# A transformer stack with early fusion on one core: moving the zeroing of a scratch table, c's loads, the tail bias windows and the pieces of the dense stream

### What is the reference?

```python
for i in range(L):                                   # L = 4, on layernorm(h)
    s1 = 1.0 - einsum('bhld,bhrd->bhlr', c, c) / (cn * swapaxes(cn, -1, -2)) + eye   # "COS" scores
    s2 = einsum('bhld,bhrd->bhlr', q, k) * scale                                      # "DOT" scores
    p = 0.5 * softmax(s1) + 0.5 * softmax(s2)
    attn_out = layer_norm((p @ v) @ Wo[i] + bo[i] + x, g1[i], b1[i])
    x = layer_norm(gelu(attn_out @ Wi[i] + bi[i]) @ Wo2[i] + bo2[i] + attn_out, g2[i], b2[i])
h = h + x
h = h + layer_norm((relu(ln(h) @ W1 + b1) @ W2 + b2) @ Wo + bo)
# the "tail" attention, on layernorm(h)
rel_pos = clip(rng[None, :] - rng[:, None], -16, 16) + 16
rel_scores = einsum('bhtd,tsd->bhts', q, rel_pos_emb[rel_pos])
h = h + softmax((q @ k.T + rel_scores) * scale) @ v @ out_w.T + out_b
h = h + top2_experts(layernorm(h))                   # 8 experts, fixed capacity
```

### What was edited?

It has five parts. The gaps around each norm's items in the dense stream go from 0.6 and 3.2 steps to 0.8 and 4.2. The zeroing of XD, twelve transfers issued back to back on ACT's queue at the end of P, is issued on SP's queue, four in each of three later phases at every thirtieth step. In BT the loads of c for the next phase leave the dense stream and stand behind the last unit (step 110), the two places of the windows change roles, and the first windows are loaded ten steps ahead of the phase; A0 begins with five steps without attention. The mending of ten of the twelve heads goes from DVE (six operations for a head) to POOL (six for a head, each on two tiles), at other steps. In the leads of AT and BT dense items are put back to the last multiple of six steps.

```diff
@@ -94,11 +94,11 @@
     return (cost, event)
 
 
-def norm_items(stage, shifted, space=0.6):
+def norm_items(stage, shifted, space=0.8):
 
     for pair in range(3):
         yield from (item(0, "ln_s", stage, pair), gap(space))
-    yield from (item(0, "ln_a", stage), item(0, "ln_r", stage), gap(3.2))
+    yield from (item(0, "ln_a", stage), item(0, "ln_r", stage), gap(4.2))
     for pair in range(3):
         yield from (item(0, "ln_g", stage, pair), gap(space))
     if shifted:
@@ -269,7 +269,8 @@
     yield from (item(0.6, "lg"), item(0, "lgout"), gap(1))
 
 
-FIX_AT = {32: 2, 56: 3, 96: 4, 104: 5}
+FIX_AT = {8: 2, 24: 3, 96: 4, 97: 5}
+FIX_DVE = (8, 9)
 
 
 def layer_steps():
@@ -357,17 +358,19 @@
 
 
 LOADS = [(0, "ldq", g) for g in range(NG)]
-FIX = [(n, "fix", h) for h, n in enumerate((0, 0, 3, 5))]
+XZ = 12
+FIX = [(0, "fix", h) for h in range(G)]
 ORDER = {
     "P": ((), [*start_items(0), *pre_items(0, 0, True, False)], []),
-    "A0": (layer_steps(), [*tail_post_items(1, False), *start_items(1), *pre_items(1, 2, True, True)], LOADS),
+    "A0": ([()] * 5 + layer_steps(), [*tail_post_items(1, True), *start_items(1), *pre_items(1, 2, True, True)], LOADS),
     "B": (layer_steps(), [*post_items(0, False, False), *pre_items(0, 2, True, False)], LOADS),
     "A": (layer_steps(), [*post_items(1, True, False), *pre_items(1, 2, True, True)], LOADS),
     "B3": (layer_steps(), [*post_items(0, False, False), *tail_pre_items(0, 2)], LOADS),
     "AT": (tail_steps(), [*post_items(1, True, True), *tail_pre_items(1, 2)],
-           [(-14, "win", 0), (-14, "win", 1), *[(-8 + n, *fix) for n, *fix in FIX], *LOADS]),
-    "BT": (tail_steps(), [*tail_post_items(0, True), *start_items(0), *pre_items(0, 2, True, False)],
-           [(-10, "win", 1), (0, "ldq", 0), (0, "win", 0), *LOADS[1:], *[(5 + n, *fix) for n, *fix in FIX]]),
+           [(-14, "win", 0), (-14, "win", 1), *[(-11 + n, *fix) for n, *fix in FIX], *LOADS]),
+    "BT": (tail_steps(), [*tail_post_items(0, True), *start_items(0), *pre_items(0, 2, False, False)],
+           [(-10, "win", 0), *[(-7 + n, *fix) for n, *fix in FIX], *LOADS[0:1], (0, "win", 1), *LOADS[1:],
+            *[(110, "ldc", g) for g in range(NG)]]),
     "Z": ((), [gap(5), *tail_post_items(1, False)], []),
 }
 SLOT = {"P": (None, 0), "A0": (0, 1), "B": (1, 0), "A": (0, 1), "B3": (1, 0), "AT": (0, 1), "BT": (1, 0), "Z": (None, 1)}
@@ -460,8 +463,12 @@
                 if c is None:
                     x += what
                 else:
-                    place[max(int(x), 0)].append((i, *what))
+                    lead = next((n for n, step in enumerate(steps) if any(e[0] == "unit" for e in step)), 0)
+                    n = max(int(x), 0)
+                    place[n - n % 6 if 6 <= n < lead else n].append((i, *what))
                     x += c / rate
+            for k in range(XZ // 3 if 2 <= i < 5 else 0):
+                place[20 + 30 * k].append((i, "xz", XZ // 3 * (i - 2) + k))
             for n, *what in fixed:
                 if n < 0:
                     early[at + n].append((i, *what))
@@ -518,7 +525,7 @@
                "h1out": (("h1_out", 16),), "xfout": (("xf_out", 16),), "lgout": (("lg_out", 16),),
                "ldh": (("h_in", 16),), "w_rest": (("w_rest", 80),), "w_first": (("w_first", 64),),
                "ge": (("gelu_act", 1),), "hx": (("hx_dve", 1),), "xx": (("xx_dve", 1),), "bs": (("bs_dve", 1),),
-               "ln_a": (("lnv_dve", 1),), "ln_r": (("lnr_pool", 1),), "fix": (("fix_dve", 1),),
+               "ln_a": (("lnv_dve", 1),), "ln_r": (("lnr_pool", 1),), 
                "negmax": (("neg_dve", 1),), "ct": (("chh_act", 1),), "cm": (("cm_pool", 1),),
                "cs": (("cs_pool", 1),), "cd": (("cd_dve", 1),),
                "addb": (("addb_pool", 1),)}
@@ -541,6 +548,8 @@
             self.add(i, "split_pool", 1)
         elif name == "split" and x[0] == "q" and x[2] == 0:
             self.add(i, "ab_dve", 1)
+        elif name == "fix":
+            self.add(i, "fix_dve" if x[0] in FIX_DVE else "fix_pool", 1)
         elif name == "store":
             o, m = x
             self.add(i, f"pd_{o}{m}", 64 if o == "c" else 32)
@@ -739,6 +748,7 @@
         F = sb("F", [P, 3, S], F32)
         SQT = sb("SQT", [P, NT, D], F32)
         NEWTON = sb("NEWTON", [P, 4, 2 * NT, HB], F32)
+        BAND = sb("BAND", [P, 2, WIN], F32)
         NORM2 = sb("NORM2", [P, 2 * NT, HB], F32)
         PARTS_ = sb("PARTS", [P, 4, 2, S], F16)
         PARTS = PARTS_[0:FC]
@@ -751,7 +761,11 @@
         CL, CR = CLR[:, 0], CLR[:, 1]
         DW0 = sb("DW0", [P, G, NT, WIN], F32)
         DW1 = CLR[:].rearrange("p a h t -> p (a h t)").bitcast(F32).rearrange("p (h t x) -> p h t x", h=G, t=NT)
-        window = lambda h: (DW1 if h // G == 1 else DW0[:])[:, h % G]
+
+        def window(v, h):
+
+            return (DW1 if (h // G == 1) != (v.kind == "BT") else DW0[:])[:, h % G]
+
         VROW = H * (DH + 1) + DH - 1
         VV = sb("VV", [P, 2, NT, VROW], F32)
         values = lambda s, ts, g: VV[:, s, ts, g * G * (DH + 1):(g + 1) * G * (DH + 1)].rearrange(
@@ -815,7 +829,6 @@
 
         w_once, const_ready, blk_in = sem("w_once"), sem("const_ready"), sem("blk_in")
         xd_zero = sem("xd_zero")
-        XZ = 12
         XZW = 2 * S * H * XL // (XZ * P)
         once = [(idf[:], a["ident"]), (W1T[:], a["W1T"]), (W2T[:], a["W2T"]),
                 (WoT[:], a["WoT"]), (WqkvT[:], a["WqkvT"]), (WoutT[:], a["WoutT"]), (Wg[:], a["Wg"]),
@@ -907,7 +920,7 @@
                                     queries[rows(par), pair, half * HALF:(half + 1) * HALF], start=True, stop=True)
             if v.tail:
                 for par in range(2):
-                    last = rel_window(v, window(2 * pair + par), kt, half, slot + par) or last
+                    last = rel_window(v, window(v, 2 * pair + par), kt, half, slot + par) or last
             v.inc(last, "sc_ps")
 
         def pe_av(v, n, run, kind, g, half, kt):
@@ -932,7 +945,7 @@
             if i % (8 * NT) == 0:
                 v.wait_ge(f"qk_in{pair // 2}", 16 * NRD[pair // 2])
             if v.tail and i % (4 * NT) == 0:
-                v.wait_ge("fix_dve", 2 * pair + 2)
+                v.wait_ge("fix_dve", 2) if pair == 4 else v.wait_ge("fix_pool", 2 * pair + 2 - 2 * (pair > 4))
             out = PS[:, v.bank(use), 0:HALF]
             last = v.eng.matmul(out, AQ[rows(par), pair, qt * P:(qt + 1) * P],
                                 AK[rows(par), pair, half * HALF:(half + 1) * HALF], start=True, stop=True)
@@ -942,7 +955,7 @@
                 if k1 > k0:
                     x0 = k0 - (qt * P - 32)
                     last = v.eng.matmul(out[:, k0 - half * HALF:k1 - half * HALF], idf[:],
-                                        window(2 * pair + par)[:, qt, x0:x0 + k1 - k0], start=False, stop=True,
+                                        window(v, 2 * pair + par)[:, qt, x0:x0 + k1 - k0], start=False, stop=True,
                                         skip_group_check=True)
             v.inc(last, "ring_ps")
 
@@ -1228,7 +1241,7 @@
         def fix_window(v, h):
 
 
-            w = window(h)
+            w = window(v, h)
             v.wait_ge(f"win_in{h}", 16)
             for t in range(NT):
                 ins = v.eng.scalar_tensor_tensor(out=w[:, t], in0=MASK[:], scalar=RE[:, v.attn, t, h:h + 1],
@@ -1264,7 +1277,7 @@
                 else:
                     v.inc(dve.tensor_reduce(MX[:, half, h * NT + qt:h * NT + qt + 1], src, AX.X, ALU.max),
                           "max_dve")
-            elif event == "fix":
+            elif event == "fix" and x[0] in FIX_DVE:
                 fix_window(v, *x)
             elif event == "negmax":
                 g, = x
@@ -1478,6 +1491,20 @@
                 v.wait_abs("pool_step", state["sp"])
                 v.inc(pool.tensor_tensor(low, spread, high, ALU.subtract), "split_pool")
 
+        def pool_fix(v, h):
+
+            pool = v.eng
+            w = window(v, h)
+            v.wait_ge(f"win_in{h}", 16, "bs_dve", 0)
+            for t in range(0, NT, 2):
+                v.link(pool.tensor_tensor(BAND[:], MASK[:].unsqueeze(1).broadcast_to([P, 2, WIN]),
+                                          RE[:, v.attn, t:t + 2, h:h + 1].broadcast_to([P, 2, WIN]), ALU.mult),
+                       "pool_step")
+                ins = pool.tensor_tensor(w[:, t:t + 2], w[:, t:t + 2], BAND[:], ALU.add)
+                if t + 2 < NT:
+                    v.link(ins, "pool_step")
+            v.inc(ins, "fix_pool")
+
         def pool_event(v, event, x):
             pool = v.eng
             state = v.state
@@ -1502,6 +1529,9 @@
                           "addb_pool")
             elif event == "split":
                 pool_split(v, state, *x)
+            elif event == "fix" and x[0] not in FIX_DVE:
+                v.wait_ge("fix_pool", x[0] - 2 * (x[0] > FIX_DVE[0]))
+                pool_fix(v, x[0])
             elif event == "cs":
                 pair, = x
```

(17 more changed lines are left out.)

### What did one profiled run look like?

One profiled execution on the slowest core, in us unless ns is written; L12 is line 12 of the kernel. 1 busy time (PEld: TensorE's weight loads), 2 busy tenths in 40 slices (PEclk: granted clock), 3 DMA queues, 4 the chain that ended last, 5 costly groups with the idle time before them and its releaser, 6 DMA issues. The chain is left out here.

```text
span 5467.7 us, 73023 instructions
## 1 busy us (share of the span) xinstructions
PE 4566.2 (84%) x28170; PEld 1960.0 (36%) x28170; DVE 2858.4 (52%) x7033; ACT 2369.8 (43%) x3133; POOL 951.6 (17%) x1599
## 2 busy tenths in 40 slices
PE   1388899888988889997889889988898899884885
PEld 1123333333333344543333333333333354432553
DVE  2266565565565655453655656556556664542112
ACT  0265656656656532222556565665665413021110
POOL 4120211212202020111112021121220202021111
PEclk9699999999999998877999999999999889686997
DMA  4610202202102031301121030230221302212342
GB/s 135 249 55 19 66 23 65 66 15 72 49 21 83 6 75 39 85 27 46 35 69 49 20 84 7 60 86 1 66 63 28 75 20 53 55 58 72 95 109 72
DMA packets 241375, 324.45 MB, mean 59 GB/s; under 512 B 66263, under 2 KB 220995, under 8 KB 237712
## 3 DMA queue, kind: packets, MB, share of 16 engines
q1 hardware_dynamic: 230080, 279.03, 18.6%
q10 hardware_dynamic: 4816, 31.88, 1.5%
q0 software_dynamic: 6144, 9.02, 0.8%
HBM read 187.38 MB, written 136.84 MB: 59 GB/s over the span
## 5 line engine op out<-in xcount | busy, mean ns | idle before, releaser
L1108 ACT ACTIVATE E<-PS 128x768 f32<-128x768 f32 x2592 | 2027.0, 810 | 1979.1 <-PE PS L906 1449.8
L1265 DVE TENSOR_REDUCE MX<-PS 128x1 f32<-128x384 f32 x2304 | 1186.4, 549 | 599.0 <-PE PS L937 591.3
L920 PE MATMUL PS<-E,VV 128*32 128x384 f32 x10368 | 1154.1, 517 | 1.2 <-ACT E L1108 0.6
L937 PE MATMUL PS<-AK,AQ 64*128 64x384 f16 x2880 | 772.0, 350 | 182.7 <-DVE MX L1265 96.0
L906 PE MATMUL PS<-AQ,AK 64*128 64x384 f16 x2880 | 495.7, 343 | 75.0 <-DMA AQ<-scratch_RD 47.6
L1489 POOL TENSOR_SCALAR NEWTON<-MV 128x6 f32<-128x6 f32 x54 | 12.9, 239 | 2800.7 <-DVE MV L1332 2800.7
L906 PE MATMUL PS<-CLR 64*128 64x384 f16 x2304 | 393.9, 338 | 78.6 <-DMA CLR<-scratch_PDI 66.3
L1262 DVE TENSOR_REDUCE MX<-PS 128x3 f32<-128x384 f32 x576 | 304.0, 553 | 249.5 <-PE PS L944 180.8
L906 PEld LDWEIGHTS PS<-AQ,AK 64*128 64x128 f16 x2880 | 139.1, 94 | 719.4 <-issue 352.4
L937 PEld LDWEIGHTS PS<-AK,AQ 64*128 64x128 f16 x2880 | 235.4, 97 | 405.4 <-DVE MX L1265 183.5
L1286 DVE COPY OS<-PS 128x384 f32<-128x384 f32 x216 | 119.7, 554 | 443.4 <-PE PS L920 441.8
(11 more groups left out here) (203 smaller groups left out, 4984.6 us busy)
## 6 DMA issues: line engine op xcount, KB each, us to landing
scratch_PDI<-PARTS SPq DMA_DIRECT2D x220, 288.0 KB, 3.9
CLR<-scratch_PDI SPq DMA_DIRECT2D x136, 192.0 KB, 3.6
scratch_XD<-DW ACTq DMA_DIRECT2D x12, 1914.0 KB, 30.8
DW<-scratch_XD SPq DMA_DIRECT2D x32, 576.0 KB, 6.7
AK<-scratch_PDI SPq DMA_DIRECT2D x80, 192.0 KB, 3.5
AQ<-scratch_PDI SPq DMA_DIRECT2D x80, 192.0 KB, 3.8
CLR<-scratch_PDI SPq DMA_DIRECT2D x136, 96.0 KB, 2.5
w<-in_W SPq DMA_DIRECT2D x16, 768.0 KB, 5.7
```

The source lines that it names most:

```text
L920: last = v.eng.matmul(PS[32 * j:32 * j + 32, AVB, 0:HALF], VV[:, v.attn, kt, (g * G + j) * (DH + 1):(g * G + j) * (DH + 1) + 32], half_of( ...
L937: last = v.eng.matmul(out, AQ[rows(par), pair, qt * P:(qt + 1) * P], AK[rows(par), pair, half * HALF:(half + 1) * HALF], start=True, stop= ...
L1108: v.inc(v.eng.activation(halves(exp_tile(u)), src, ACT.Exp, bias=bias, scale=scale), "e_act")
L1265: v.inc(dve.tensor_reduce(MX[:, half, h * NT + qt:h * NT + qt + 1], src, AX.X, ALU.max), "max_dve")
```

### What were the times without the change?

| what | value |
|---|---|
| time, median of 3 runs | 5476.94 us (5473.2 to 5484.48) |
| the profiled execution: time, span | 5469.53 us, 5467.7 us |
| busy share PE, DVE, ACT, POOL | 84%, 52%, 43%, 17% |
| mean granted TensorE clock | 0.908 |
| granted clock at 2300 to 2350 us (lead of the first BT), at 4700 to 4750 us (lead of the second) | 0.50, 0.50 |
| PE busy in the same two stretches of 50 us | 47.06 us, 44.81 us |
| DMA of 150 to 200 us | share 1.01, 408 GB/s |
| zeroing of XD: 12 transfers of 1914 KB on ACT's queue, median from issue to landing | 30.8 us |
| c's loads (CLR from scratch), median from issue to landing | 3.6 us (192 KB), 2.5 us (96 KB) |
| mending of the windows on DVE (line 1234), 192 records, median of one | 411 ns |

### What happened to the run time?

Faster: a run takes 2.6% less time than it did.

The changed kernel takes 5333.36 us (median of four runs, 5331.57 to 5337.51), against 5475.07 us of the kernel before: a ratio of 0.974, 95% interval 0.9723 to 0.9757, 141.7 us off. The profiled execution's span went from 5467.7 to 5332.1 us.

The account below looks back on a forecast made before the run. Where the change acts, PE was taken to be held up by in-order queues rather than its own work. Terms 52 + 46 - 8 + 15 - 20 = 85 us off gave 5392 us, range 5335 to 5432 us.

Parts of the forecast that it names:

- the cost in the tails: In the four tails, POOL's additions ahead of the products stand behind its mending: 5 us for each, 20 us back.
- The start: Between P and A0, PE waits 66.3 us for c's loads behind the zeroing; spreading the zeroing thinly takes about 52 us off.
- The wider gaps: Around each norm's items in the dense stream, the wider gaps were put at nothing.
- The end of BT: Last group's bias rows wait behind twelve loads of c, PE 23.6 us; moving the loads takes 46 us off both BT.
- The second A0's wait: Second A0 waits for its own loads, and its pieces at step 4 for the last normalisation: 8 us back.
- The leads: The 4.6 us window wait at BT's beginning goes and DVE sheds mending: 15 us off; POOL's mending gives 20 us back.
- the strongest way to the other side: POOL's mending keeps all four leads at half clock, 30 us each; with SP's queue blocked, about 5490 us; slower given 0.04.

### Why was the prediction wrong?

The kernel became 141.7 us faster (5475.07 to 5333.36), where 85 us were forecast with 5335 us as the lower bound. The main cause is that three waits behind queues that work in order are gone or shorter: the zeroing in one go ahead of the first c loads (put back alone, the kernel takes 50 us more), the norms, where by the traces DVE waits for POOL's reciprocal root with maxima behind it (their gaps put back alone: 54 us more), and c's loads ahead of the bias rows in BT (moved alone in the kernel before: 64 us off). Against them, POOL's mending and the grouping cost about 39 us, most of it in the tails (both taken back: 39 us less). 50 + 54 + 64 - 39 = 129 of 142 us; the rest lies within the intervals of these ratios, 9 to 20 us each. Where the norms' gaps were put at nothing the prediction failed first, and where the cost in the tails was put at 5 us for each it failed the other way.

- The start, 52 us forecast: right. PE's wait for c's loads went from 66.31 to 2.53 us, A0's first unit from 208.5 to 153.7 us, and putting the zeroing back costs 50 us. The first A0 ends 63 us earlier; with the zeroing put back it still ends 13 us earlier than before, so that part has another cause, which no run isolates.
- The wider gaps "at nothing": this is the step that failed. They are worth 54 us, about as much as the zeroing, and the prediction gave no reason for putting them at nothing. A norm also holds up what has nothing to do with it: DVE stands at the first scaling until POOL has the root (1.76 us at one norm, with the wide gap 0.94; over the whole kernel 85.4 us, then 39.8), the maxima behind it are late, and PE waits for their banks (6.2 us in one phase, then 5.0). Each of the twelve plain phases is 1.4 to 4.3 us shorter, 36 us in all: 22 us of PE's idle time, and 14 us of its busy time, with the same matmuls at a higher mean clock (0.97 to 0.98, against 0.95 to 0.96 with the gaps put back). Most of the rest is in the tails. That the gaps are the cause is shown; that the root's wait is the way is read from the traces, and the closer spacing of the other dense items, which wider gaps bring with them, was not tested apart.
- The end of BT, 46 us forecast for the bias rows that waited behind c's loads: the mechanism was right. Moving the loads alone in the kernel before took 64 us off by the ratio (55 to 74), 48 us off the two BT by the trace; PE's waits of 23.6 and 24.0 us are gone, and with them the granted clock of 0.50 (1.2 GHz) in the 20 us around them.
- The second A0's wait, 8 us given back: it did not come. The loads are issued at 2505.5 us, with PE's last unit; PE fills their time with transposes and products (4.07 us of products in one piece), waits 1.1 us at the longest, and starts its first unit at 2515.2 us. The phase is 8.8 us shorter, not longer.
- The leads, 15 us off for a wait at BT's beginning and for DVE's lighter load, and 20 us back, as 5 us in each of four tails for POOL's mending: too small by far on the side that gives back. The wait at BT's beginning did not go: PE waited 4.6 us, and waits 3.9 us. Before, the row names no releaser, but DVE's mending of the first two heads ended at 2289.64 us, 0.1 us ahead of PE's start; now PE waits for DVE's additions, which stand behind POOL's mending. In AT it is worse. Mending four heads on POOL took 23.7 us, as forecast (25), but the delay that it makes isn't 5 us. The windows land at 1879.5 us, 7 us ahead of AT, and the mending ends at 1903 us. These are POOL's, DVE's and PE's timelines of the changed kernel in the first AT:

```profile
1879.49 0.83 POOL L1500 TENSOR_TENSOR BAND<-MASK,RE 128x384 f32<-128x384 f32 x1 [23.77 <-DMA DW<-scratch_XD]
...
1903.14 2.89 POOL L1528 TENSOR_TENSOR XX<-XX,brow 128x384 f32<-128x384 f32 x3
```

```profile
1904.24 0.56 DVE L1312 TENSOR_TENSOR T<-PS,XX 128x384 f32<-128x384 f32 x1 [14.94 <-POOL XX L1528]
...
1919.87 5.26 DVE L1367 SCALAR_TENSOR_TENSOR A<-T,MV,brow 128x192 f32<-128x192 f32 x6
1925.06 6.01 DVE L1375 SCALAR_TENSOR_TENSOR A<-A,SD,brow 128x192 f32<-128x192 f32 x6
```

```profile
1904.94 0.48 PE L950 MATMUL PS<-AK,AQ 64*128 64x384 f16 x1 [11.11 <-DVE T L1312]
...
1929.14 1.52 PE L992 MATMUL PS<-idf,A 128*96 128x128 f32 x6 [9.79 <-DVE A L1375]
```

DVE waits 14.9 us for POOL's additions, PE 11.1 us for DVE. Then the grouping puts the whole norm, twelve operations of DVE, and the transposes that need it at neighbouring groups of steps: DVE does the twelve in a row, at over double their length while POOL mends the next heads, and PE waits 9.8 us more. With PE's waits goes the clock. First the changed kernel, then the kernel before:

```profile
1886.50:1906.50 20.00, 8.65 (x40) 7.41 (x40) 2.74 (x6) 0.97 (x2) 18.27 (x20) 0.68 0.80 197
1906.50:1926.50 20.00, 11.30 (x31) 5.50 (x30) 16.04 (x35) 0.00 (x0) 14.18 (x27) 0.50 0.00 0
1926.50:1946.50 20.00, 16.45 (x44) 8.63 (x45) 11.92 (x19) 2.26 (x3) 13.36 (x15) 0.50 0.00 1
```

```profile
1971.90:1991.90 20.00, 17.76 (x72) 12.07 (x72) 12.98 (x36) 0.97 (x2) 2.80 (x14) 0.76 0.54 123
1991.90:2011.90 20.00, 18.73 (x64) 10.04 (x65) 13.62 (x29) 2.26 (x3) 2.90 (x3) 0.82 0.00 1
2011.90:2031.90 20.00, 17.64 (x64) 11.63 (x63) 11.82 (x27) 5.53 (x3) 0.00 (x0) 0.91 0.00 1
```

These are three windows of 20 us from AT's beginning (busy us and count of PE, weight loads, DVE, ACT, POOL; then granted clock, DMA share, GB/s). In the changed kernel PE is busy for 8.65 and 11.30 us in the first two, and the clock granted is 0.68 in the first and 0.50 in the other two; before, PE was busy for over 17 us in each, at a clock of 0.76 to 0.91. AT became 31.5 and 29.1 us longer. The prediction named this as the strongest way to the other side, at 30 us in each of the four tails: it came in the two AT, and not in the two BT, which became 39.2 and 37.8 us shorter. With the mending back on DVE at its old steps and the grouping undone, AT is at 315.7 and 307.9 us, while B3, where the mending begins, goes from 239 to 246 us. By that profile 9 of the 39 us lie in the first A0, where neither acts, so the tails' share is nearer 30. Undone one at a time, mending and grouping each gave about as much in time (37 and 35 us) as both together (39 us); how the loss is shared between them stays open, since the mending alone was undone at a step that made B3 wait instead.

So the start held, the end of BT held in kind, and two terms were wrong in opposite directions: 54 us were missed at the gaps, and the tails' loss, 39 us by the ratio, was put at a net of 5. That the two partly cancel in the sum is luck.

### What carries over to other kernels?

When one list orders all engines, an event that waits costs whatever stands behind it in its queue: look, for every wait of an engine that is not the bottleneck, at what is queued behind it, for that is where a gap of one more step, or a load moved behind a small urgent transfer, pays. A change that takes work off a busy engine is paid for by the first result that now stands behind this work on the other engine: find that result, and the time at which the moved work's inputs land, before counting the gain. A step that looks like nothing in each phase is worth multiplying by the number of phases: 3 us in each of twelve made 36 us.

### What did the runs show of the hardware?

DVE pays when it and POOL work at once on SBUF, the on-chip memory that both read. DVE's scalings in AT's first norm, which read two tensors in SBUF, take 410 ns each before the change and with the mending on DVE (407 to 414 ns); beside POOL's mending they take 984 and 1065 ns (medians of six each). DVE's maxima beside the same mending, which read PSUM, stay at 556 ns (550 before), and POOL's products stay at 829 ns (827 to 866). The Trainium skill ("SBUF — State Buffer", section "SBUF: two separate sides") tells of one pair of SBUF ports that DVE and GpSimd share by an exclusive lock, taken among others by a DVE operation with two inputs in SBUF against a GpSimd operation that reads SBUF, the other side standing still meanwhile. The trace agrees in that DVE's operations get longer; POOL's do not in this stretch, so by the measurement the loss here is DVE's alone.

Single profiles of the tails are uneven, and the granted clock of TensorE with them. In AT's second 20 us, with the same program up to there, the clock was 0.82 in the profile of the kernel before and 0.50 in that of the kernel with c's loads moved, and AT took 305.9 and 316.5 us. BT took 285.5 us in the changed kernel and 304.3 us in the one with the zeroing put back, which has the same BT; in windows of 20 us its clock stayed at 0.50 until 120 us behind the mark, against 100 us. The plain phases repeat within about 3 us. A difference of ten us in one tail of one profile is no finding; the ratios of the timed runs carry the verdicts here.
